# Depthwise pass: tap matrices loaded in four strips of 32 partitions

**Profile.** The page is one execution under the profiler, slowest core; times in us unless marked ns, Lnnn a source line. Parts: engine busy times, 40 slices in busy tenths (PEclk is TensorE's granted clock), DMA queues, the critical chain, the costliest instruction groups (busy, mean ns, idle before and its releaser), DMA issues. The chain is left out here.

```text
span 2813.2 us, 54957 instructions
## 1 busy us (share of the span) xinstructions
PE 2412.2 (86%) x21392; PEld 1635.7 (58%) x21392; DVE 1602.8 (57%) x2851; ACT 1323.9 (47%) x2312; POOL 299.2 (11%) x188
## 2 busy tenths in 40 slices
PE   0028999999999999999699999967886999999998
PEld 0016666666666666665366666657884555555555
DVE  8955565646464656564677777721112555555555
ACT  3225252424252424240577777721114666666664
POOL 2323130303030303030000000000000000000000
PEclk9998999999999999999899999988998999999999
DMA  9976666666666666661565665579994545454553
GB/s 391 418 312 225 231 237 233 228 230 217 231 222 230 225 236 220 233 226 67 180 205 198 202 203 195 195 272 373 374 343 169 195 171 197 163 195 168 188 181 112
DMA packets 277427, 639.34 MB, mean 227 GB/s; under 512 B 14737, under 2 KB 162705, under 8 KB 276113
## 3 DMA queue, kind: packets, MB, share of 16 engines
q1 hardware_dynamic: 261200, 560.29, 57.6%
q0 software_dynamic: 16064, 76.55, 7.0%
HBM read 459.15 MB, written 177.64 MB: 226 GB/s over the span
## 5 line engine op out<-in xcount | busy, mean ns | idle before, releaser
L605 PE MATMUL pc<-xh,wdh 128*128 128x392 f16 x1536 | 512.2, 333 | 49.8 <-DVE wdl L507 28.8
L605 PE MATMUL pc<-xh,wdl 128*128 128x392 f16 x1536 | 511.8, 333 | 1.0 <-issue 1.0
L605 PE MATMUL pc<-xl,wdh 128*128 128x392 f16 x1536 | 512.5, 334 | 0.0
L507 DVE SCALAR_TENSOR_TENSOR wdl<-pm,wdh 128x512 f16<-128x512 f32 x384 | 264.9, 690 | 402.9 <-ACT wdh L453 395.4
L453 ACT ACTIVATE wdh<-pm 128x512 f16<-128x512 f32 x384 | 227.3, 594 | 564.9 <-PE pm L592 564.9
L592 PEld LDWEIGHTS pm<-bg,wr 128*128 128x128 f16 x9216 | 332.2, 100 | 86.1 <-DMA wr<-wpair 22.6
L592 PE MATMUL pm<-bg,wr 128*128 128x64 f16 x9216 | 345.0, 196 | 29.6 <-DMA wr<-wpair 28.9
L1059 PE MATMUL pq<-dq,tz 128*128 128x224 f32 x1024 | 210.8, 371 | 59.4 <-issue 37.0
L520 DVE SCALAR_TENSOR_TENSOR xg<-pc,xg 128x392 f32<-128x392 f32 x384 | 203.9, 559 | 77.3 <-PE pc L605 77.2
L1059 PEld LDWEIGHTS pq<-dq,tz 128*128 128x128 f32 x1024 | 205.4, 202 | 64.8 <-issue 39.3
L605 PEld LDWEIGHTS pc<-xh,wdh 128*128 128x128 f16 x1536 | 150.9, 98 | 136.2 <-issue 51.8
(11 more groups left out here) (143 smaller groups left out, 3602.1 us busy)
## 6 DMA issues: line engine op xcount, KB each, us to landing
wr<-wpair SPq DMA_DIRECT2D x384, 512.0 KB, 4.2
vd<-dt SPq DMA_DIRECT2D x32, 1024.0 KB, 6.1
tz<-gd SPq DMA_DIRECT2D x16, 2048.0 KB, 19.7
dq<-vd SPq DMA_DIRECT2D x8, 4096.0 KB, 25.8
od<-ot SPq DMA_DIRECT2D x8, 3584.0 KB, 22.1
hq<-hd SPq DMA_DIRECT2D x32, 896.0 KB, 5.8
wt<-od SPq DMA_DIRECT2D x32, 896.0 KB, 4.7
xs<-in_x SPq DMA_DIRECT2D x32, 784.0 KB, 23.1
```

The source lines that it names most:

```text
L507: dve.scalar_tensor_tensor(wdl[:, H, :, u, :], pm[u % 4][:, :].rearrange("p (b m) -> p b m", b=GS), 1.0 / GSC, wdh[:, H, :, u, :], ALU.mul ...
L605: last = pe.matmul(pc[k][:, 0:NT], wk[:, H, i, u, :], xk[:, i, c, k, dy:dy + IMG, :], start=(c == dy == 0 and wk is wdh and xk is xh), sto ...
```

**Old kernel.**

| | before |
|---|---|
| median of three runs | 2815.76 us (2814.16 to 2819.58) |
| the profiled execution's own time | 2814.73 us |
| its span in the trace | 2813.2 us |
| granted TensorE clock, mean | 0.965 |
| depthwise pass, first transfer issued | 1855.82 us |
| depthwise pass, first matmul to last matmul begun | 1874.0 to 2121.6 us |
| first transfer of the attention stage issued | 2135.42 us |
| TensorE busy with depthwise matmuls (L1059) | 210.8 us, 1,024 matmuls |
| VectorE copies of the pass (L1085) | 40.0 us, 64 of 625 ns |
| transfer of one tap turn (L1017), issue to landing, median | 19.7 us, 2,048 KB |
| load of values (L1021), the same | 25.8 us, 4,096 KB |
| store of results (L1027), the same | 22.1 us, 3,584 KB |

**Reference program.**

```python
v_img = v.reshape(B, d, H, W)                       # B=32, d=256, H=W=28
dw = lax.conv_general_dilated(v_img, dwc_w, window_strides=(1, 1), padding='SAME',
                              feature_group_count=d, dimension_numbers=('NCHW', 'OIHW', 'NCHW'))   # 5x5
dw = dw + dwc_b[None, :, None, None]
y = attn + dw
```

**Change tried.** A tap turn is loaded by four transfers, one for each strip of 32 partitions, each without the columns that are zero in the whole strip: 162, 164, 164 and 162 columns of 256. The columns left out are set to zero by VectorE once per buffer, at the start of the pass, and TensorE waits for this at the first use of each buffer. The four transfers of a turn count up one semaphore, and TensorE waits for all of them.

```diff
+        STRIPS = [(max(P - 34 - FC * k, 0), min(2 * P, 2 * P + 2 - FC * k)) for k in range(FP)]   # FC = 32, FP = 4
...
             def taps(u):
                 need(sp, d_full, TC // 2 * (u - TB + 1))
-                src = bass.AP(gd.tensor, gd.offset + u * TC * GT, [[1, P], [GT, TC], [1, 2 * P]])
-                sp.dma_start(tz[:, u % TB], src).then_inc(t_in[u % TB], 16)
+                for k, (a, b) in enumerate(STRIPS):
+                    src = bass.AP(gd.tensor, gd.offset + u * TC * GT + FC * k + a, [[1, FC], [GT, TC], [1, b - a]])
+                    sp.dma_start(tz[FC * k:FC * k + FC, u % TB, :, a:b], src).then_inc(t_in[u % TB], 16)
...
                     if ch % TC == 0:
-                        pe.wait_ge(t_in[u % TB], 16 * (u // TB + 1))
+                        pe.wait_ge(t_in[u % TB], 16 * FP * (u // TB + 1))
+                        if u < TB:
+                            pe.wait_ge(z_ok, u + 1)
...
         @block.vector
         def _(dve):
+            for u in range(TB):
+                for k, (a, b) in enumerate(STRIPS):
+                    for first, end in ((0, a), (b, 2 * P)):
+                        if first < end:
+                            last = dve.memset(tz[FC * k:FC * k + FC, u, :, first:end], 0.0)
+                last.then_inc(z_ok, 1)
```

More of the change, by code:

```diff
@@ L1006, in depthwise @@
         t_in, q_in, o_out = [sem(f"t_in{k}") for k in range(TB)], [sem(f"q_in{k}") for k in range(2)], [sem(f"o_out{k}") for k in range(2)]
-        d_full, act_free, dve_free = sem("d_full"), sem("act_free"), sem("dve_free")
+        d_full, act_free, dve_free, z_ok = sem("d_full"), sem("act_free"), sem("dve_free"), sem("tz_zero")
         block = ctx.enter_context(nc.Block())
         TURNS, PAIRS = C // TC, C // 2
+        STRIPS = [(max(P - 34 - FC * k, 0), min(2 * P, 2 * P + 2 - FC * k)) for k in range(FP)]
         EACH = QW // 4
```

**Estimate beforehand.** Transfers were taken to bound the depthwise pass. Taps, cut to 2.67 MB a group but at 219 GB/s, would take 12.2 us against 12.0 before, so nothing is won: 2815 us, range 2788 to 2838.

**Outcome.** Slower: a run takes 0.93% more time than it did.

The changed kernel takes 2841.55 us, median of four runs (2840.33 to 2845.44), against 2815.03 us of the kernel before in the same runs: ratio 1.0093, 95% interval 1.0076 to 1.0111. It is slower by 26.5 us, and the time lies above the range that was given (2788 to 2838 us).

A forecast was written before the change was run, and what follows sets the result against it.

The forecast's parts named there:

- What bounds the pass: Depthwise pass: transfers on one queue set the pace, a group every 32 us; TensorE idles 5 to 7 us before most.
- The mechanism: Tap loads: a strip writes into 32 partitions only, which may reach half of the write paths; 219 GB/s, 12.2 us a group.
- The faster rival: Depthwise pass: 2.67 MB of taps at the unchanged rate take 7.7 us, 4.4 less per group; 2786 us, chance of faster 0.41.
- a fixed cost per row: Tap loads: a variant of the gain in which each row costs a fixed time, giving nearer 2792 us instead of 2786.
- the cap on the gain: Depthwise pass: TensorE's idle time limits the gain; seven waits give about 28 us and the earlier start 2 us.
- The slower rival: Queue of the pass: 48 further transfers cost about 0.36 us each, 17 us in all, so 2833 us; chance of slower 0.33.

**Why the prediction was wrong.**

The forecast was no change, 2815 us: the strips would save 36% of the tap bytes and pass them at half of the rate, and the two would cancel. The kernel took 2841.55 us, 26.5 us more.

**The main cause.** Each transfer of tap matrices (taps) of the changed kernel fills 32 neighbouring partitions, and transfers into neighbours pass at little more than half of the rate. With the kernel before changed in this alone, whole rows in four such strips, it took 2897.5 us against 2817.1, and its taps passed at 197 GB/s in place of 348. With the same transfers and rows, but every fourth partition in each, the kernel took 2817.5 us and the taps passed at 348 to 349 GB/s. Reading the strips of neighbours from separate places in DRAM left the time at 2899.3 us, so it is the destination that counts. Two halves of 64 neighbours were as slow as four strips of 32, 2898.7 us at 196 GB/s. The values of a group of 32 channels wait in the queue behind these taps, and TensorE waits for the values. In the changed kernel a group therefore takes 35.35 us in place of 31.98 from the second on, some 3.5 us more at each of the seven waits between groups, the first included, and the first matmul begins 20.2 us after the first issue in place of 18.2.

The two parts of the change, narrowing and strips, apart and together:

| tap transfers | whole rows of 1,024 bytes | narrow rows of 648 to 656 bytes |
|---|---|---|
| all 128 partitions in one transfer | 2817.1 us, 348 GB/s | 2793.4 us, 279 GB/s |
| four strips of 32 neighbours | 2897.5 us, 197 GB/s | 2841.6 us, 165 to 184 GB/s |

(The narrow kernel with one transfer leaves out the taps outside 164 columns.)

**What bounds the pass** was read rightly: transfers, with TensorE idle ahead of each group. With the bytes cut, in one transfer over all 128 partitions, the kernel was 23.7 us faster.

**The mechanism was right; the step that failed is its price.** The prediction held that 32 partitions may reach half of the write paths, and took for this half of the best rate shown anywhere in the pass, 438 / 2 = 219 GB/s, hence 2.67 MB / 219 GB/s = 12.2 us of taps in a group, against 12.0 before: nothing won, nothing lost. But 438 GB/s is the rate of the values, which arrive in long rows; taps in rows of 1,024 bytes had never passed faster than 348. If the other work of a group still takes 31.98 - 12.0 = 20.0 us, the taps of the changed kernel took 35.35 - 20.0 = 15.4 us. That is an estimate of 173 GB/s, beside 165 to 184 in the stretches read: 3.2 us more per group than forecast, some 23 us over seven waits, and 2 us at the start. Half of the rate that taps themselves had, 348 / 2 = 174 GB/s, would have given 15.3 us and a time of about 2840 us. That this agrees so closely is partly luck: whole rows in strips kept 197 / 348 = 57% of their rate, and the narrow rows lose a little more.

The chances did not follow the argument either: no change was called likeliest and was given 0.26, a gain 0.41.

**The faster rival**, 2786 us with taps at an unchanged 348 GB/s, or 2792 with a fixed cost per row, did not come about because the strips of neighbours lost the rate. Even with all partitions filled at once the narrow rows passed at 279 GB/s, so a group gained 31.98 - 29.55 = 2.4 us and not 4.4. That the total, 2793.4 us, lies next to 2792 proves little: the prediction gave no price for a row, and the profiled run of this kernel, 2798.0 us, was only 16.7 us faster than that of the kernel before. TensorE's idle time, named as the cap on the gain, was one only at the first of the seven waits, where TensorE now ran on without a pause; ahead of every later group it was still idle for 2.5 to 4.3 us.

**The slower rival** came near in time, 2833 us, for a wrong reason: a cost of about 0.36 us for each of 48 further transfers. The kernel with 48 further transfers and every fourth partition in each was at 1.0002 of the time before, 95% interval 0.9992 to 1.0012.

**The memsets**, by which VectorE sets the columns left out to zero, were rightly charged with nothing: they began at 1858.0 us, and the first matmul waited for the values until 1877.78 us. Not all of them ran ahead of it, as the prediction had it: they ended at 1884 us, still before the last buffer was used.

The Trainium skill, page "SBUF — State Buffer", section "Door 1: The DMA port swizzle", says that the path (there called a port) goes by certain bits of the partition number, that within a half of 64 partitions those 32 apart share one, and that the first 64 partitions are thus no better than the first 32. These runs agree: 197 GB/s with strips of 32 neighbours, 196 with halves of 64, 348 with all 128 or with every fourth.

What stays open: how much of the further fall from 197 to some 173 GB/s belongs to the length of the narrow rows and how much to where they start; it was not tried. That the loss lies with the destination partitions is shown; what lies between the DMA engines and those partitions was not looked into.

**What to carry to other kernels.**

Before a load is cut into strips of partitions, ask which partitions each transfer fills: 32 or 64 neighbours on one side of partition 64 nearly halved the rate here (197 and 196 GB/s against 348), while 32 partitions spread over all 128 kept it. Spreading would not have saved this change: the taps move by one column from partition to partition, so a strip of every fourth partition has hardly a column that is zero throughout, and nothing could be left out. When a change halves a rate, halve the rate that this very transfer had, with its own rows, and not the best rate in the profile. Fewer bytes are worth something only at the rate at which the rest still passes, so ask for the new rate before counting bytes.

**What the runs showed of the hardware that was not expected.**

Rows of 656 bytes, in one transfer over 128 partitions, passed at 279 GB/s where rows of 1,024 bytes passed at 348 and the long rows of the values at 426 to 438: cutting a row by 36% cut its time by only about 20% (12.0 to 9.6 us per group). The narrow rows also start elsewhere, and the two were not told apart. Four transfers in place of one, each spread over all 128 partitions, cost nothing: 2817.5 us against 2817.1. And with strips of neighbours the sixteen counts of a load of values, which itself fills all partitions, came up to 7.7 us apart, against at most 1.9 us in the kernel before and 2.4 us with every fourth partition.
